# Layers 2 and 4 of a graph network: spreading 1/sum and turning it, in place of turning the attention output to rows and back

### What does this kernel compute?

```python
def _L1_gnn_ref(x, encoding_bias, Wq, Wk, Wv, bv, Wo, bo):
    ...                                   # 12 heads of 32
    a = jnp.einsum('bnhd,bmhd->bhnm', q, k) * SCALE + encoding_bias[:, None, :, :]
    pad_mask = jnp.all(a == 0, axis=-1)
    a = jnp.where(pad_mask[..., None], -jnp.inf, a)
    a = jnp.nan_to_num(jax.nn.softmax(a, axis=-1))
    o = jnp.einsum('bhnm,bmhd->bnhd', a, v).reshape(B, N, HIDDEN)
    return o @ Wo.T + bo
x = _layernorm(x + _L0_gnn_ref(...)); x = _layernorm(x + _L1_gnn_ref(...))
x = _layernorm(x + _L2_gnn_ref(...)); x = _layernorm(x + _L3_gnn_ref(...))
```

### Which lines change?

In layers 2 and 4, 1/sum (zero for a row to be masked) is spread on VectorE in step 3 to `rz_wide`, 32 columns a head, 768 columns for the two node tiles. TensorE turns `rz_wide` in step 5 into two banks; VectorE multiplies the banks with `oT` in step 6 and writes the product over `rz_wide`; ScalarE makes its high part in step 7 and VectorE its low part in step 8. `o` and both turns of the output are gone. Row sums, maxima and reciprocals are laid out by node tile and head (`row_of`). Bank turns and semaphore counts follow.

```diff
-NAT, ONT = 4, 8
+NAT = 4
+WEIGH, TURN, SCALE, HI, LO = 3, 5, 6, 7, 8
...
-HEADS_USE = {False: (3, 4, 5), True: (5, 8, 11)}
-END_USE = {False: (6, 7), True: (12, 13, 15, 16, 18, 19)}
-ATT_USES = {False: 5, True: 9}
+HEADS_USE = {False: (3, 4, 5), True: (5, 6, 3)}
+END_USE = {False: (6, 7), True: (0, 1, 0, 1)}
+ATT_USES = {False: 5, True: 7}
...
# TensorE
                             elif gr == GROUPS - 1:
+                                pe.wait_ge(oT_ready.h, oT_ready.at(g, 1))
                                 if is_graph(i, n - 1):
-                                    pe.wait_ge(att_free.h, att_free.at(graph(i, n - 1), 2 * QT + 1))
+                                    pe.wait_ge(att_free.h, att_free.at(graph(i, n - 1), QT + 1))
                             elif is_graph(i, n - 1):
-                                pe.wait_ge(att_free.h, att_free.at(graph(i, n - 1), 1 + gr * (QT if L.proj else 1)))
+                                pe.wait_ge(att_free.h, att_free.at(graph(i, n - 1), 1 + gr))
...
-                        if prev and L.proj and s == ONT:
-                            pe.wait_ge(att_free.h, att_free.at(graph(i, b - 1), QT))
-                            for q in range(QT):
-                                ps = end_bank(L, b - 1, QT + q)
-                                if cur and q == 1:
-                                    pe.wait_ge(oT_ready.h, oT_ready.at(graph(i, b), 1))
-                                for c in range(KC):
-                                    mm = t_.transpose(ps[:, P * c:P * c + P], L.o[:, q, P * c:P * c + P], ident[:])
-                                mm.then_inc(att_full.h, 1)
+                        if prev and L.proj and s == TURN:
+                            pe.wait_ge(rz_step.h, rz_step.at(graph(i, b - 1), 3))
+                            pe.wait_ge(oT_ready.h, oT_ready.at(graph(i, b - 1), 2))
+                            if is_graph(i, b - 2):
+                                pe.wait_ge(att_free.h, att_free.at(graph(i, b - 2), 2 * QT))
+                            for gr in range(GROUPS):
+                                if gr == 2:
+                                    mm.then_inc(att_full.h, 1)
+                                    pe.wait_ge(oT_ready.h, oT_ready.at(graph(i, b - 1), GROUPS))
+                                ps = end_bank(L, b - 1, gr // 2)
+                                for q in range(QT):
+                                    mm = t_.transpose(ps[:, N * (gr % 2) + P * q:N * (gr % 2) + P * q + P],
+                                                      L.rz_wide[:, q, P * gr:P * gr + P], ident[:])
+                            mm.then_inc(att_full.h, 1)
...
# ScalarE
+                        if prev and L.proj and s == HI:
+                            act.wait_ge(scaled.h, scaled.at(graph(i, b - 1), 1))
+                            a_.activation(L.onT[:, 0, :, :].rearrange("p c n -> p (c n)"),
+                                          L.rz_wide[:].rearrange("p q d -> p (q d)"), ACT.Copy
+                                          ).then_inc(scaled_hi.h, 1)
...
+                            if L.proj and gr == 0 and is_graph(i, n - 1):
+                                act.wait_ge(scaled.h, scaled.at(graph(i, n - 1), 1))
                             act.wait_ge(heads_full.h, heads_full.at(graph(i, n), gr + 1))
                             a_.activation(L.oT[:, gr, :], heads_bank(L, n, gr)[:, 0:N],
                                           ACT.Copy).then_inc(oT_ready.h, 1)
...
# VectorE
+                        if prev and L.proj and s == WEIGH:
+                            dve.wait_ge(exp_done.h, exp_done.at(gp, H))
+                            v_.reciprocal(L.rz[:, pb, :, :], L.total[:, pb, :, :]).then_inc(rz_step.h, 1)
+                            dve.wait_ge(abs_done.h, abs_done.at(gp, H // 2))
+                            v_.scalar_tensor_tensor(
+                                out=L.absmax[:, pb, :, :], in0=L.negmax[:, pb, :, :], scalar=0.0,
+                                in1=L.absmax[:, pb, :, :], op0=ALU.not_equal, op1=ALU.max).then_inc(rz_step.h, 1)
+                            wait_apart(dve, rz_step, rz_step.at(gp, 2))
+                            if is_graph(i, b - 2):
+                                dve.wait_ge(scaled_split.h, scaled_split.at(gpp, 1))
+                            v_.scalar_tensor_tensor(
+                                out=L.rz_wide[:].rearrange("p q (h d) -> p (q h) d", h=H),
+                                in0=L.absmax[:, pb, :, :].broadcast_to([P, QT * H, HD]), scalar=0.0,
+                                in1=L.rz[:, pb, :, :].broadcast_to([P, QT * H, HD]), op0=ALU.is_gt, op1=ALU.mult
+                            ).then_inc(rz_step.h, 1)
...
+                        if prev and L.proj and s == SCALE:
+                            dve.wait_ge(oT_ready.h, oT_ready.at(gp, GROUPS))
+                            dve.wait_ge(att_full.h, att_full.at(gp, QT))
+                            wide = L.rz_wide[:].rearrange("p q d -> p (q d)")
+                            turned = L.oT[:].rearrange("p g n -> p (g n)")
+                            v_.tensor_tensor(wide[:, 0:2 * N], end_bank(L, b - 1, 0)[:], turned[:, 0:2 * N], ALU.mult
+                                             ).then_inc(att_free.h, 1)
+                            ins = v_.tensor_tensor(wide[:, 2 * N:], end_bank(L, b - 1, 1)[:, 0:N], turned[:, 2 * N:],
+                                                   ALU.mult)
+                            ins.then_inc(att_free.h, 1)
+                            dve.wait_ge(att_free.h, att_free.at(gp, QT))
+                            dve.sem_inc(scaled.h, 1)
+                        if prev and L.proj and s == LO:
+                            dve.wait_ge(scaled_hi.h, scaled_hi.at(gp, 1))
+                            low(L.onT[:, 1, :, :].rearrange("p c n -> p (c n)"),
+                                L.rz_wide[:].rearrange("p q d -> p (q d)"),
+                                L.onT[:, 0, :, :].rearrange("p c n -> p (c n)")).then_inc(scaled_split.h, 1)
```

More of the change, by code:

```diff
@@ L143, in __init__ @@
         if self.proj:
-            self.steps = 3 + BEGUN
+            self.steps = BEGUN
         elif self.attn:
@@ L164, in alloc @@
             self.edge = sb(n + "edge", [P, T, N])
-            self.negmax, self.total = sb(n + "negmax", [P, NH, QT]), sb(n + "total", [P, NH, QT])
-            self.rz = sb(n + "rz", [P, NH, QT])
+            rows = [P, GP, QT * H, 1] if self.proj else [P, NH, QT]
+            self.negmax, self.total, self.rz = sb(n + "negmax", rows), sb(n + "total", rows), sb(n + "rz", rows)
             self.probs = sb(n + "probs", [P, NPB, QT, N])
@@ L176, in alloc @@
             self.oT = sb(n + "oT", [P, GROUPS, N])
-            self.o = sb(n + "o", [P, QT, D])
             if self.proj:
-                self.absmax = sb(n + "absmax", [P, NH, QT])
+                self.rz_wide = sb(n + "rz_wide", [P, QT, D])
+                self.onT = sb(n + "onT", [P, 2, GROUPS, N], F32R)
+                self.absmax = sb(n + "absmax", rows)
                 self.fold = sb(n + "fold", [P, QT, N // 2])
                 self.folded = sb(n + "folded", [P, FOLDS, QT, FOLDED])
-                self.onT = sb(n + "onT", [P, QT, 2, KC, P], F32R)
                 self.o_bias = sb(n + "o_bias", [P, D])
             else:
+                self.o = sb(n + "o", [P, QT, D])
                 self.neg_beta = sb(n + "neg_beta", [P, 1])
@@ L198, in alloc, with row_of @@
             self.c = sb(n + "c", [P, QT, D])
+    def row_of(self, tile, n, h, q):
+        if self.proj:
+            return tile[:, n % GP, H * q + h, :]
+        return tile[:, H * (n % GP) + h, q:q + 1]
     def bias_loads(self, w):
@@ L359, in build @@
         oT_ready = sem("oT_ready")
-        att_hi = sem("att_hi")
+        rz_step = sem("rz_step")
+        scaled = sem("scaled")
+        scaled_hi = sem("scaled_hi")
+        scaled_split = sem("scaled_split")
         att_free = sem("att_free", 2)
@@ L411, in enter @@
                 oT_ready.per = GROUPS
-                att_free.per = (3 if L.proj else 1) * QT
+                att_free.per = (2 if L.proj else 1) * QT
                 att_full.per = att_free.per
                 heads_full.per = GROUPS
-                att_hi.per = QT if L.proj else 0
+                rz_step.per = 3 if L.proj else 0
+                scaled.per = scaled_hi.per = scaled_split.per = 1 if L.proj else 0
                 sc_full.per = sc_read.per = exp_done.per = ptp_full.per = H
@@ L623, in keep_residual @@
                     if L.proj:
-                        pool.wait_ge(att_free.h, att_free.at(graph(i, n - 2), 3 * QT))
+                        pool.wait_ge(att_free.h, att_free.at(graph(i, n - 2), 2 * QT))
                     else:
@@ L858, in half @@
                             mm.then_inc(heads_full.h, 1)
-                        if prev and s == NAT:
+                        if prev and not L.proj and s == NAT:
```

(29 more changed lines are left out.)

### What did one profiled run look like?

The page is one execution under the profiler, slowest core; times in us unless marked ns, Lnnn a source line. Parts: engine busy times, 40 slices in busy tenths (PEclk is TensorE's granted clock), DMA queues, the critical chain, the costliest instruction groups (busy, mean ns, idle before and its releaser), DMA issues. The chain is left out here.

```text
span 3720.9 us, 100897 instructions
## 1 busy us (share of the span) xinstructions
PE 3535.7 (95%) x27136; PEld 3170.1 (85%) x27136; DVE 2906.2 (78%) x10168; ACT 2393.7 (64%) x7736; POOL 1903.5 (51%) x2700
## 2 busy tenths in 40 slices
PE   7999999979999999996999999999996999999998
PEld 6888888868999999995888888888985899999997
DVE  5888888886777777775788888888885777777777
ACT  5878787876888888884223232322323888888887
POOL 2222222225666666663444454445543666666665
PEclk9999999999999999998999999999998999999999
DMA  5556655555555555544010110111002555555553
GB/s 152 134 133 143 140 138 134 137 132 131 129 128 130 126 132 125 133 117 115 19 39 30 34 34 24 34 35 34 27 26 68 129 127 129 129 128 130 126 133 94
DMA packets 193937, 375.97 MB, mean 101 GB/s; under 512 B 25521, under 2 KB 132273, under 8 KB 193713
## 3 DMA queue, kind: packets, MB, share of 16 engines
q1 hardware_dynamic: 193712, 373.79, 41.3%
HBM read 96.87 MB, written 50.33 MB: 40 GB/s over the span
## 5 line engine op out<-in xcount | busy, mean ns | idle before, releaser
L1230 DVE CUSTOM_DVE_ANT_0 L_shifted<-scores,L_edge 128x256 f32<-128x256 f32 x2304 | 872.8, 420 | 425.4 <-PE scores L799 301.3
L1038 ACT ACTIVATE L_probs<-L_shifted,L_negmax 128x256 f32<-128x256 f32 x2304 | 1151.3, 508 | 48.7 <-DVE L_negmax L1230 48.3
L671 POOL TENSOR_TENSOR L_fold<-L_shifted 128x256 f32<-128x256 f32 x768 | 573.8, 747 | 457.7 <-DVE L_negmax L1230 423.3
L822 PE MATMUL probsT<-ident,L_probs 128*128 128x128 f32 x4608 | 697.1, 273 | 7.7 <-ACT L_pT L1053 3.5
L702 POOL TENSOR_TENSOR L_hp<-L_hp,L_rows 128x384 f32<-128x384 f32 x384 | 408.5, 1071 | 438.3 <-ACT L_hp L1089 437.5
L1053 ACT ACTIVATE L_pT<-probsT 128x512 f32<-128x512 f32 x960 | 569.0, 593 | 67.6 <-PE probsT L822 67.6
L822 PEld LDWEIGHTS probsT<-ident,L_probs 128*128 128x128 f32 x4608 | 534.4, 141 | 17.1 <-issue 9.2
L799 PE MATMUL scores<-L_kq_stack 96*128 96x256 f32 x2304 | 503.3, 300 | 11.0 <-DVE L_negmax L1230 6.1
L734 PE MATMUL proj<-L_w_hi,L_xT_odd 128*128 128x384 f32 x1728 | 490.3, 349 | 1.0 <-ACT L_hp L1089 0.8
L734 PE MATMUL proj<-L_w_hi,L_xT 128*128 128x384 f32 x1728 | 487.8, 348 | 0.6 <-DVE L_v L1202 0.4
L1089 ACT ACTIVATE L_hp<-proj 128x384 f32<-128x384 f32 x384 | 188.7, 492 | 457.4 <-PE proj L734 457.3
(11 more groups left out here) (114 smaller groups left out, 7241.7 us busy)
## 6 DMA issues: line engine op xcount, KB each, us to landing
L_kq_stack<-L_kq_parts SPq DMA_DIRECT2D x1152, 192.0 KB, 4.0
x_after<-y SPq DMA_DIRECT2D x96, 384.0 KB, 4.2
x_tiles<-x_after SPq DMA_DIRECT2D x96, 384.0 KB, 3.2
adj_tiles<-adj SPq DMA_DIRECT2D x128, 256.0 KB, 3.4
x_tiles<-x SPq DMA_DIRECT2D x32, 384.0 KB, 3.2
out<-y SPq DMA_DIRECT2D x32, 384.0 KB, 4.2
stage<-L_gnn_Wk SPq DMA_DIRECT2D x3, 576.0 KB, 8.5
stage<-L_gnn_Wq SPq DMA_DIRECT2D x3, 576.0 KB, 6.6
```

The costliest lines, as they stand in the source:

```text
L671: g_.tensor_tensor(L.fold[:], L.shifted[:, h % NSH, :, 0:N // 2], L.shifted[:, h % NSH, :, N // 2:N], ALU.add).then_inc(fold_half.h, 1)
L822: mm = t_.transpose(pt_ps[h % 2][:, N * kt + P * q:N * kt + P * q + P], L.probs[:, h % NPB, q, P * kt:P * kt + P], ident[:])
L1038: ins = a_.activation(L.probs[:, s % NPB, q, :], L.shifted[:, s % NSH, q, :], ACT.Exp, scale=-1.0, bias=L.negmax[:, H * b + s, q:q + 1], a ...
L1230: ins = v_.tensor_tensor_reduce(L.shifted[:, h % NSH, q, :], sc_ps[h % 2][:, N * q:N * q + N], L.edge[:, QT * (n % GP) + q, :], 1.0, FMAX, ...
```

### What were the times without the change?

| | before |
|---|---|
| median of 3 runs | 3725.17 us (3723.41 to 3725.26) |
| the profiled execution: time, span | 3722.65 us, 3720.9 us |
| granted TensorE clock, mean | 0.986 |
| TensorE busy (matmul, weight load) | 3535.7 us (95%), 3170.1 us (85%) |
| VectorE busy | 2906.2 us (78%) |
| ScalarE busy | 2393.7 us (64%) |
| GpSimd busy | 1903.5 us (51%) |

### What did the forecast say?

TensorE was taken to bound layers 2 and 4: 42 us gained from removed transposes, less 6 us for lost order, gave 36 us less, or 3689 us, with a range of 3670 to 3712.

### Did it help?

The edit hardly moved the run time (-0.33%).

The changed kernel takes 3712.61 us (median of 8 runs, 3707.97 to 3715.15) against 3723.98 us (8 runs, 3722.8 to 3728.86) for the kernel before: ratio 0.9967, 95% interval 0.9956 to 0.9978. It is faster, by 11.4 us. The forecast was 36 us, and the time lies just above the range.

The account below looks back on a forecast made before the run.

Parts of the forecast that it names:

- the value of what was removed: Layers 2 and 4, TensorE: one set of six transposes fewer a graph gains 0.65 us, 42 us over 64 graphs.
- the term for lost order: Layers 2 and 4: the moved order of work may eat 0.1 us a graph, 6 us in all.
- the 0.7 us of work that it saw added to VectorE in each graph: Layers 2 and 4: VectorE loses four 384-column passes, gains four of 768; some 0.7 us more, on an engine with idle time.
- the tight places: Steps 5 and 7: hardly any slack; if VectorE is late, TensorE waits 0.6 us at each, giving 3760 us; slower 0.06.
- the turn of the spread in step 5: TensorE reaches it at about 1424.85, the spread is ready at about 1424.7: hardly any slack.
- the bank for the next heads' product in step 7: VectorE's first multiply must free its bank before this product, again by a narrow margin.
- the chain from the statistics to the end of the spread: VectorE from step 3: statistics end about 1422.9, reciprocal and mask about 0.7 us, spread about 1 us, ready about 1424.7.

### Why was the prediction right in direction and wrong in size?

The main cause of the outcome: the six transposes taken out of each graph are worth 39.7 us, and 28 us of that is given back to the new order of VectorE's work at a graph's end, which the forecast priced at 6. The largest part with a cause that is shown is in layer 2: VectorE stands still some 4.2 us in every round of its loop, for nothing that the profile names. In the old order these stops made layer 2 longer by 7 us, in the new one by 12. Of the rest, 5 us in layer 2 and 6 in layer 4 are there without a stop, and what holds them is open.

The period below is the time from one graph's remaining set of transposes to the next graph's; the spread is VectorE's pass that lays 1/sum out over 768 columns.

**Right: the value of what was removed.** The forecast took the 0.65 us between two starts, not the 0.82 us of busy time, for a set of six transposes: 42 us for 64 graphs. The kernel before with that set left out and nothing else moved took 3685.24 us, 39.7 us less; its period in layer 4 fell from 26.47 to 25.83 us, by 0.64. In layer 2 it fell by 0.79 (26.70 to 25.91).

**Wrong: the term for lost order.** The forecast allowed 0.1 us a graph, 6 us in all, for new waits, and put the 0.7 us of work that it saw added to VectorE in each graph at nothing. The runs give 28 us in place of the 6. Against the kernel with the set merely left out, the changed kernel has periods longer by 0.17 us in layer 4 (26.00 for 25.83) and by 0.50 us in layer 2 (26.41 for 25.91). In the profiled executions the two differ by 3709.2 - 3680.3 = 28.9 us. From the first to the last remaining set of a layer, 809.0 and 791.9 us, layer 2 has 17 of these; layer 4 has 6 (797.6 and 791.5); the other 6 lie ahead of, between and behind these stretches. With VectorE's loop of layer 2 written out in line, the stretch of layer 2 of the changed kernel takes 797.0 us: 12 of its 17 us are gone. The same edit takes the kernel before from 815.9 to 809.0 us there.

**Missed: VectorE's stop in the loop of layer 2.** It was in the trace before: VectorE waited there 36 times, 56.4 us in 650 us, for nothing that the profile names, up to 4.5 us at a time and once a round for more than 4. The forecast read VectorE's chain from a graph away from that stop and left the stop out of the sum. How dear a stop is depends on the order behind it. With the loop written out the stops vanish, and the period of layer 2 falls by 0.43 us in the changed kernel (26.41 to 25.98) but by 0.22 in the kernel before (26.70 to 26.47); the kernel before with the set left out has the stops (53.0 us in 650) and still 25.91 us. In the changed kernel VectorE comes out of a stop late, and then meets the 1/sum chain and the 0.96 us spread already in step 3: in every second graph of layer 2 TensorE's weight loads wait 0.3 us for the spread and 0.3 us for VectorE's key and query parts, and both waits go with the stops. With that loop written out in both kernels the change is worth 3707.58 - 3688.92 = 18.7 us, so that even without the stop the change falls short of the 36 us.

The Trainium skill, "Runtime: NRT & Kernel Launch", section "Instruction fetch mechanics", says that a taken branch whose target lies outside the small window of loaded instructions stalls the engine until that page is fetched. The trace agrees: the stop comes once a round and goes when the loop is written out, and DMA packets of the kind `instruction`, 8 KB each, move when it comes. Of the changed kernel's 12 stops in 1000 to 1640 us each has one of these packets that starts within 0.3 us of the stop's start and another 1.4 to 1.8 us in; so has each of the 13 stops of layer 3, one 0.1 to 0.4 us ahead of its start and one 2.8 to 3.6 us in. In 2960 to 3640 us, in layer 4, VectorE does not stop and there is no such packet. With the loop written out, 23 packets move in 1000 to 1640 us, where 60 did, and VectorE's stops come to 0.5 us in all. The pages count them over the whole kernel, changed kernel first, then with the loop written out:

```profile
q14 instruction: 182, 1.49, 0.1%
```

```profile
q14 instruction: 75, 0.61, 0.0%
```

Which engine a packet is for does not show, and why layer 4 needs none was not tried.

**Half right: the tight places.** The forecast named the turn of the spread in step 5 and the bank for the next heads' product in step 7. Without a stop the chain from the statistics to the end of the spread took 1.3 us, where about 1.7 was forecast. The spread ends 0.6 us ahead of the turn, and the heads' product idles 0.17 us as it does everywhere, so neither costs in layer 4. The wait that does show there was not on the list: the second turn of the next input in step 10 waits 0.28 us in each graph for VectorE, which now has a 0.95 us low part in step 8, ahead of the split that this turn needs, while TensorE has lost the 0.65 us of transposes that used to stand there.

**Open: what holds layer 4 at 26.00 us.** With the low part moved behind the split that wait was gone, yet the period fell by 0.07 us, not 0.17; TensorE waited for the key and query parts instead. Taking away the 0.51 us in which VectorE waits for its own multiplies left the period at 25.98; VectorE then waited for ScalarE's exponentials. Each wait that went was followed by another, and the runs do not single out what sets the period. GpSimd's longer fold, told below, and the longer ends of the layers were seen in the trace and not tried apart.

### What carries over to other kernels?

Price a removal by leaving the work out with all else in place: here that gave 40 us, and the difference to the real change priced the new order at 28 us. VectorE, 78% busy, for which TensorE's matmuls waited 0.6 us in 400, was not free to take a denser order: look for an engine's stops over whole rounds of the loop, in each layer, before its slack is counted. When an edit changes the time, see in which stretch: four of the six kernels tried gained 10 us or more in layer 3, whose code they do not touch.

### What did the runs show of the hardware that was not expected?

VectorE's stop at a loop's end is 4.2 us a round in layer 2 and 5 us in layer 3, absent in layer 4, and changed when code elsewhere in VectorE's program became longer or shorter: removing a wait and a signal in layers 2 and 4 took layer 3's stops from 66.2 to 31.8 us. What a stop costs does not follow from its sum: layer 3 took 1194.3 us with 13 stops of about 5 us, 1183.6 with 42.6 us in stops of at most 2.0, and 1182.7 with none.

At the end of layer 2, TensorE waits 1.9 us for the spread and 3.2 us for the low part of the last graph. Behind these waits the mean granted clock of 1703 to 1711 us is 0.65 of full speed, part of it at the lower of the two levels, 1.2 GHz. The kernel before has waits of 0.9 and 1.3 us at that place and a granted clock of 1.00 in 1704 to 1713 us. Ahead of these stretches both kernels are below full speed too (0.80 in 1680 to 1697 us of the changed kernel, 0.91 in 1685 to 1704 before), so the waits are not the whole of it. The windows view, changed kernel first (columns: stretch, length, busy time of TensorE, its weight loads, VectorE, ScalarE, GpSimd, granted clock, DMA share, GB/s):

```profile
1703.00:1711.00 8.00, 5.20 (x18) 4.88 (x18) 3.88 (x8) 0.60 (x1) 0.00 (x0) 0.65 0.39 132
```

```profile
1704.00:1713.00 9.00, 6.29 (x49) 4.92 (x48) 5.58 (x15) 1.26 (x3) 0.89 (x2) 1.00 0.20 65
```

GpSimd's fold, which was not touched, went from a mean of 748 to 796 ns in layer 4: in one graph there most took 748 ns and the slowest 1373, which began 0.18 us into VectorE's low part. VectorE has new passes with both inputs in SBUF, the spread and the low part. The Trainium skill, "SBUF — State Buffer", section "SBUF: two separate sides", says that such a pass and a GpSimd operation that reads SBUF lock each other out for a whole instruction. The longer fold agrees with that; no run isolates it.
